# A graph network kernel: the split of edge weights into three bf16 parts moves from VectorE to GpSimd

### What is the reference?

```python
def graph_conv(x, src, dst, W_rel, W_root, b):            # layer 0, twice, with relu
    agg = segment_sum(x[src], dst)
    return agg @ W_rel + b + x @ W_root
# layer 1, twice: a mean weighted by edge_weight
h_q = leaky_relu(h @ Qw.T + Qb)
h_agg = segment_sum(h_q[src] * edge_weight[:, None], dst) / segment_sum(edge_weight, dst)[:, None]
h = normalize(leaky_relu(concat([h, h_agg], 1) @ Ww.T + Wb))
# layer 2: sums over neighbours with 1/sqrt(degree) on both sides
# layer 3: per edge an MLP of two layers, mean over the edges of each target
x = layernorm(x + layer(x))                               # after each of the four
```

### Which lines change?

The five steps of a split go from VectorE's program to GpSimd's, with a semaphore `parts_split` that VectorE waits for ahead of a chunk's first product. GpSimd splits chunk c-3 ahead of the gathers for chunk c, and the last three chunks at the end. GpSimd waits until the chunk is laid and until the hots that used the parts' buffer are made.

```diff
+            def split(c):
+
+                w = weight_w[:, c % 2, :]
+                parts = [parts_w[:, c % 2, :, k, :] for k in range(3)]
+                pool.wait_ge(chunk_laid, c + 1)
+                if c >= 2:
+                    pool.wait_ge(hots_made, (c - 1) * CHUNK_OCTS)
+                part(g.tensor_copy(parts[0], w.unsqueeze(2).to_broadcast([P, P, 2])))
+                part(g.tensor_tensor(left_w[:, :], w, parts[0][:, :, 0], ALU.subtract))
+                part(g.tensor_copy(parts[1], left_w[:, :].unsqueeze(2).to_broadcast([P, P, 2])))
+                part(g.tensor_tensor(left_w[:, :], left_w[:, :], parts[1][:, :, 0], ALU.subtract))
+                part(g.tensor_copy(parts[2], left_w[:, :].unsqueeze(2).to_broadcast([P, P, 2])))
+                pool.engine_nop().then_inc(parts_split, 1)
+
             pool.wait_ge(coarse_found, 1)
             fine_lines(0, SOON, 0)
             for c in range(WCH):
                 if c == SOON // HALVES:
                     for which in range(1, len(FINE_ROWS) - 1):
                         fine_lines(FINE_ROWS[which], FINE_ROWS[which + 1], which)
+                if c >= FETCHES:
+                    split(c - FETCHES)
                 pool.wait_ge(rows_found, sum(HALVES * (c + 1) > first for first in FINE_ROWS[:-1]))
                 if c >= FETCHES:
                     pool.wait_ge(chunk_turned, c - FETCHES + 1)
...
+            for c in range(WCH - FETCHES, WCH):
+                split(c)
...
+                if o % CHUNK_OCTS == 0:
+                    dve.wait_ge(chunk_laid, c + 1)
                 v.tensor_tensor(paired(ones_of), ramp(iota_c[:, :], CW), spread(column2, CW), ALU.is_equal)\
...
                 dve.wait_ge(columns_made, o + 1)
+                if o % CHUNK_OCTS == 0:
+                    dve.wait_ge(parts_split, c + 1)
                 v.tensor_tensor(products.rearrange("p (a k) n -> p a k n", k=3),
...
             shape(0)
-            split(0)
...
                 if k == 1 and c + 1 < WCH:
                     shape(c + 1)
-                if k == 6 and c + 1 < WCH:
-                    split(c + 1)
```

More of the change, by code:

```diff
@@ L413, in build @@
         coarse_found, fine_fetched = sem("coarse_found"), [sem(f"fine_fetched{s}") for s in range(5)]
+        part_step, parts_split = sem("part_step"), sem("parts_split")
         iotas, consts, build_step = sem("iotas"), sem("consts"), sem("build_step")
@@ L539, in fine_lines @@
                         bass.IndirectOffsetOnAxis(coarse_i[:, b:b + 1], 0)).then_inc(fine_fetched[which], 16)
+            g = nc.gpsimd
+            part = Steps(pool, part_step)
+            def split(c):
[10 more added lines that the diff above has]
+                pool.engine_nop().then_inc(parts_split, 1)
             pool.wait_ge(coarse_found, 1)
@@ L608, in shape @@
                     .then_inc(chunk_shaped, 1)
[L610 to L619, removed]
             def spread(number, columns):
```

### What did one profiled run look like?

The page is one execution under the profiler, slowest core; times in us unless marked ns, Lnnn a source line. Parts: engine busy times, 40 slices in busy tenths (PEclk is TensorE's granted clock), DMA queues, the critical chain, the costliest instruction groups (busy, mean ns, idle before and its releaser), DMA issues.

```text
span 3619.0 us, 103714 instructions
## 1 busy us (share of the span) xinstructions
PE 3202.5 (88%) x44902; PEld 2016.7 (56%) x44903; DVE 2509.2 (69%) x4161; ACT 1467.9 (41%) x3681; POOL 1015.4 (28%) x922
## 2 busy tenths in 40 slices
PE   4777777769999899999989998878799999999998
PEld 3666666654444344434444344333476777777776
DVE  7999999956565836666677767223476777777777
ACT  4898999946662212001100000000144444444444
POOL 6422222000001100000000000000177777777775
PEclk9999999979999899999999999999899999999999
DMA  4888888867879677999999998999855655555553
GB/s 153 333 351 347 354 352 344 352 251 254 306 254 346 225 272 269 393 404 400 356 393 390 386 364 281 239 240 242 210 153 152 166 146 156 162 153 155 157 155 84
DMA packets 594906, 967.81 MB, mean 267 GB/s; under 512 B 349611, under 2 KB 446315, under 8 KB 581947
## 3 DMA queue, kind: packets, MB, share of 16 engines
q1 hardware_dynamic: 562904, 910.73, 71.5%
q0 software_dynamic: 31712, 53.16, 7.3%
HBM read 643.87 MB, written 241.22 MB: 245 GB/s over the span
## 4 chain that ended last, share of the span: by engine, by line
PE 57%; DVE 25%; DMA 11%; POOL 3%; issue 3%; ACT 2%; DVEq 0%; ACTq 0%; POOLq 0%
PE acc L2692 10%; PE acc L2640 8%; PE acc L2768 7%; DVE hot_c L648 6%; DMA arena<-a_d 5%; DVE hot_s L645 5%; PE acc L2739 5%; PE acc L2647 5%; DMA arena<-w_d 4%; PE acc L2781 4%; PE acc L2753 3%; DVE hot_c L643 2%; PE acc L2765 2%; POOL tab L1914 2%; PE acc L886 2%
## 5 line engine op out<-in xcount | busy, mean ns | idle before, releaser
L1914 POOL DMA_INDIRECT tab<-table_d,qT x735 | 751.8, 1023 | 1487.4 <-DMA table_d<-tab 1247.6
L2692 PE MATMUL acc<-arena,tab 128*64 128x512 f32 (+1 forms) x2548 | 619.0, 586 | 19.8 <-DMA arena<-w_d 17.9
L2640 PE MATMUL acc<-arena,tab 128*128 128x512 bf16 (+1 forms) x1911 | 456.8, 382 | 64.9 <-DMA arena<-a_d 60.8
L731 ACT CAST a_line<-acc 128x392 bf16<-128x392 f32 x784 | 470.4, 602 | 91.7 <-PE acc L786 83.9
L782 PE MATMUL acc<-hot_c,hot_s 64*128 64x100 bf16 x6272 | 391.7, 209 | 112.0 <-ACT w_line L731 111.7
L731 ACT COPY w_line<-acc 128x392 f32<-128x392 f32 x784 | 478.7, 614 | 0.0
L786 PE MATMUL acc<-hot_c,hot_s 64*128 64x50 bf16 x12544 | 389.6, 186 | 8.4 <-issue 8.4
L782 PEld LDWEIGHTS acc<-hot_c,hot_s 64*128 64x128 bf16 x6272 | 304.5, 94 | 162.8 <-ACT w_line L731 146.3
L2692 PEld LDWEIGHTS acc<-arena,tab 128*64 128x64 f32 x2548 | 195.7, 140 | 356.3 <-issue 304.8
L2465 DVE SCALAR_TENSOR_TENSOR arena<-acc,arena 128x512 f32<-128x512 f32 (+2 forms) x301 | 191.2, 635 | 282.1 <-ACT arena L2080 277.3
L786 PEld LDWEIGHTS acc<-hot_c,hot_s 64*128 64x128 bf16 x12544 | 350.2, 97 | 8.8 <-issue 8.8
(11 more groups left out here) (292 smaller groups left out, 4732.5 us busy)
## 6 DMA issues: line engine op xcount, KB each, us to landing
arena<-w_d SPq DMA_DIRECT2D x168, 1792.0 KB, 12.5
w_d<-w_line SPq DMA_DIRECT2D x49, 3136.0 KB
arena<-a_d SPq DMA_DIRECT2D x168, 896.0 KB, 6.3
arena<-grid_d SPq DMA_DIRECT2D x168, 512.0 KB
a_d<-a_line SPq DMA_DIRECT2D x49, 1568.0 KB
arena<-tgt_rows_d SPq DMA_DIRECT2D x84, 256.0 KB
tab<-table_d,qT POOLq DMA_INDIRECT x735
arena<-w_d SPq DMA_DIRECT2D x14, 448.0 KB, 3.9
```

Source lines behind the costliest of these rows:

```text
L731: ins = nc.scalar.copy(to[:, :, :, i * WG:(i + 1) * WG], of[:, :, m, 0:BLOCKS, :])
L1914: pool.indirect_dma_start(fetched3[:, a % FETCH_SETS, u, :], None, table3_d, bass.IndirectOffsetOnAxis(fetch_idx[:, at[0], at[1]:at[1] + 1 ...
L2640: mm(bank(6 + n % 2)[:, 0:nb * P], table[:, s, 0:2 * D], piece[:, 0:nb, d * P:(d + 1) * P], start=s == 0, stop=s == BLOCKS - 1)
L2692: last = mm(bank(6 + n % 2)[half, 0:nb * P], table[:, s * D:(s + 1) * D], w_pieces[:, i % W_SLOTS, 0:nb, d * P:(d + 1) * P], start=s < 2, ...
```

### What were the times without the change?

| | before |
|---|---|
| median of three runs | 3623.74 us |
| profiled execution | 3620.8 us |
| span of its core | 3619.0 us |
| PE busy | 3202.5 us (88%) |
| DVE busy | 2509.2 us (69%) |
| ACT busy | 1467.9 us (41%) |
| POOL busy | 1015.4 us (28%) |
| mean granted clock | 0.958 |

### What was predicted before the run?

VectorE was taken to bound the build stage, busy 98.90 us between 300 and 400 us. The late start, second chunk and steady-state credit gave 3623.7 + 57 + 6 - 15 = 3672 us, range 3642 to 3702.

### What happened to the run time?

Change in run time: +1.9%.

The changed kernel takes 3693.49 us (3689.7 to 3700.43, 4 runs) against 3622.98 us for the kernel before on the same chip (now 4 runs). The ratio is 1.0191 with a 95% interval of 1.0174 to 1.0207, so the change costs about 69 us (0.0191 x 3623; 63 to 75). The profiled execution took 3693.78 us with a span of 3691.9 us, at the same mean granted clock as before (0.958).

The account below looks back on a forecast made before the run.

Parts of the forecast that it names:

- the first product behind GpSimd's queue: At the start, chunk 0's split stands behind 44 fine-line fetches on GpSimd; first product near 97 us, 57 us late.
- The price of a fetch: At the start, each of 44 fine-line issues on GpSimd takes 1.25 us with VectorE idle; the loop ends near 93.6.
- all of the 57 us on the path: At the start, nothing downstream can work without hots, so the whole 57 us delay lengthens the kernel.
- Six more us for the second chunk: Chunk 1's split waits behind chunk 3's gathers, whose row numbers come after VectorE's sixth octet; 6 us added.
- a credit of 15 us in the steady state: Over the build's 25 chunks, splits leaving VectorE free 49 us, of which only about 15 us are credited.
- Hindrance: In the build, five more GpSimd steps a chunk wait for VectorE or hold it up; fine lines 1.49 against 1.25 us.
- ScalarE's limit: In the build, ScalarE has less than 10% of room, and hand-overs with TensorE take some of it.
- The other side: GpSimd's steps fit VectorE's gaps, ScalarE follows, 49 us return, 20 us more caught up: about 3617 us; faster, chance 0.05.

### Why the prediction held, and which steps of it were wrong

**The main cause: the first product behind GpSimd's queue.** The prediction said that the move puts the first weight split behind 44 fetches in GpSimd's program order, so that VectorE's first product starts near 97 us instead of 40.07, 57 us late. It starts at 96.33 us. With GpSimd splitting only the first three chunks, and VectorE the rest as before, the kernel takes 3671.43 us, 48 us more than before (ratio 1.0134, 1.0118 to 1.0151). The late start is the main cause of the measured 69 us (ratio 1.0191). The price of a fetch was taken from a pitch of 1.25 us with VectorE idle, and the fetches run at 1.25; the split was estimated at 0.7 us a step and took 0.5.

**The part that was overlooked at the start.** The prediction put all of the 57 us on the path, which was a little too much. In the kernel before VectorE waits 5.43 us at 89.4 to 94.8 us for fine lines that are not there yet. With the late start they are, and the wait is gone. It was in the trace of before.

**Six more us for the second chunk.** The prediction added 6 us because chunk 1's split stands behind the gathers that wait for row numbers found after the sixth octet. The order is as said (gathers at 118.07, split at 124.49), but VectorE waits 2.50 us there, about what it waits in every other chunk. The 6 us did not appear.

**The wrong step: a credit of 15 us in the steady state.** The prediction took 49 us of splits off VectorE, and gave 34 of them away to a ScalarE with less than 10% of room and to the two engines hindering each other, so that 15 us were to come back. The steady state gives nothing back; it costs. With VectorE splitting the first three chunks and GpSimd the other 22, the start is as before and the kernel takes 3639.34 us, 14 us more than before (ratio 1.0039, 1.0026 to 1.0052). A chunk loses 1.95 us of work on VectorE and gains 2.52 us of standing still. Hindrance was named, but its form was not foreseen: in the steady state the split does not overlap VectorE's work at all. Its first step is held until VectorE stops, 5.35 us on average for a step that takes 0.41 alone (it ends 0.25 to 0.28 us after VectorE's last instruction in each of the 24 splits behind the first), and then all five run while VectorE waits for them. With VectorE's wait moved one octet (2.94 us) ahead, the standing still stayed at 2.53 us and the time at a ratio of 1.0041: it is not lateness, but the need for VectorE to stop. ScalarE's limit was not put to the test, as VectorE never became faster: ScalarE is busy 89.59 us in 100 against 90.09 before.

**The sum by the trace.** Start 56.3, less the fine lines' wait 5.4, plus 24 x 2.52 - 24 x 1.95 = 13.7, together 64.6 us; the last product is 68.1 us late. Of the 3.5 left, about 2 lie in the chunk's period, which grows by 0.65 us rather than 0.57: VectorE's instructions overlap by 0.08 us when they run back to back, and a pause gives that up. The rest is not placed. The predicted 57 + 6 - 15 = 48 us gave 3672 us; the measured 3693.49 lies inside the range of 3642 to 3702, but 21 us above. That it lies inside is in part luck: some 11 us charged too much at the start (5.4 and 6) made up for part of the 29 us by which the steady state was missed (15 gained as predicted, 14 lost as measured).

**The other side.** The way to a faster kernel, some 3617 us (its terms give 3617.7), was that GpSimd's steps fit into VectorE's gaps. There are no free gaps between the hot instructions. With VectorE keeping every split and the same five steps merely added on GpSimd, the first step got in only at the end of the hots in the steady state; early in the build steps did get in between, and the hot instructions beside them grew from 1.22 to 1.51 us and from 1.40 to 1.60. That kernel took 3640.97 us, 21 us more (ratio 1.0058, 1.0040 to 1.0077), with no gain to set against it.

### What carries over to other kernels?

Work that moves to another engine takes its place in that engine's program order: read what stands ahead of its first piece, for a one-time queue of 44 issues cost about as much here (48 us) as the steady state could have returned at best (49). Before work goes to GpSimd beside a VectorE that runs back to back, look for pauses of VectorE long enough to hold it; here there were none, so the moved work was not overlapped, and VectorE waited for it at GpSimd's pace (2.52 us here for what cost it 1.95). A start that comes later can also drop waits that the early start had, so read those too before charging all of the delay.

### What did the runs show of the hardware?

In the steady state of the changed kernel a GpSimd step that reads SBUF was not let in between VectorE's back-to-back instructions with two SBUF inputs: it showed 5.50 us, and ended 0.26 us after VectorE's last one, where it takes 0.41 us by itself. The Trainium skill, SBUF — State Buffer, section "Who interferes with whom", says that a VectorE instruction with two SBUF inputs contends with a GpSimd instruction that reads SBUF, and that issue order decides which of the two blocks. The trace agrees that they contend. It shows besides that VectorE began five such instructions while GpSimd's step was out (302.5 to 307.8 us), and GpSimd had no turn between them. With the five steps added on GpSimd in the kernel before, GpSimd did have turns between hot instructions early in the build, where it came from a row of fetches and not from a long wait (14.7 to 21.8 us in the changed kernel), and VectorE's instruction then took 1.51 us instead of 1.22. What decides between the two is not shown.

The other way round, in the same kernel with the five steps added, VectorE's split steps grew while GpSimd's ran: the last cast from 0.29 to 0.51 us, the subtraction before it from 0.34 to 0.47, and the first hot instruction after them from 0.57 to 0.71.

Step by step GpSimd was slower than VectorE with nothing in its way: 0.41 us for the first cast against 0.29 and 0.49 us for a subtraction against 0.33.

GpSimd's issue of a gather changed too. Its mean fell from 1715 ns to 1210 ns when the gathers came to stand right behind the split. In the kernel before the first gather of a chunk, after a wait of 19.9 us, took some 4.0 us; behind the split the first takes 1.65. VectorE's pause is not needed for that, as with VectorE keeping its splits and the five steps merely added the mean was 1290 ns. What sets it was not tested apart. Groups of instructions on GpSimd, busy us and mean ns behind the bar, of the kernel before and then of the changed one:

```profile
L553 POOL DMA_INDIRECT fetch<-halves_in,row_of x100 | 171.5, 1715 | 398.3 <-PE acc L752 348.8
```

```profile
L573 POOL DMA_INDIRECT fetch<-halves_in,row_of x100 | 121.0, 1210 | 66.6 <-DVE row_of L608 26.2 <-issue 24.6 <-POOL parts_w L556 15.8
```
